# Graph network and slice attention on one core: the tail behind the last aggregation step is rearranged

## Chip, cores, metric

The kernel runs on one core of one Trainium2 chip. Its time is the device time of the execution in microseconds. The engines are TensorE (PE), VectorE (DVE), ScalarE (ACT), GpSimd (POOL) and the DMA queues, of which SyncE (SP) starts some.

## The reference

There are 2500 nodes with 256 features and 40000 edges of 8 types, sorted by destination.

```python
# two relational graph layers on layernorm(x), with a relu between
xW = jnp.einsum('ni,rio->rno', x, W); msg = xW[edge_type, src]
agg = jax.ops.segment_sum(msg, dst, num_segments=num_nodes)
h = agg + x @ self_w + b
# then, on layernorm of the result, 8 heads of 64, 64 slices
slice_weights = softmax((x_mid @ W_slice + b_slice) / temp)          # per node and head
slice_token = einsum('bhnc,bhng->bhgc', fx_mid, slice_weights) / (slice_norm + 1e-05)
q, k, v = slice_token @ W_q, slice_token @ W_k, slice_token @ W_v
attn = softmax(einsum('bhgc,bhkc->bhgk', q, k) * SCALE)
out_slice = einsum('bhgk,bhkc->bhgc', attn, v)
out = x + einsum('bhgc,bhng->bhnc', out_slice, slice_weights) @ W_out + b_out
```

## The kernel before

Nodes are taken in 20 tiles of 128, from the last to the first, so that step 19 works on node tile 0. Since destinations are dense at low node numbers, the steps have very unequal numbers of edges: the last of them has the most.

Layer 1 and layer 2 each have a gather on GpSimd (L362 to L368): 313 chunks of 128 edges, each one indirect DMA of message rows into one of 20 slots of a ring. A slot is taken again when TensorE has counted it free (`ring_free`, L364). SyncE turns the landings into a count in order (`landed`, L311 to L314). TensorE sums a chunk into its tile by products with a one-hot matrix (`add_rows`, L989), four chunks at a time and then singly (`add_tile`, L1001).

In layer 2, step i is followed on TensorE by `weigh(i - 1)` (L976): transposes of the normalized rows of tile i - 1, `slices(i - 2)` (the slice sums and the transposes of the weights, L954) and `logits(i - 1)` (L945). VectorE does `second(i)` (L759: sum, layernorm) and then `weights(i - 1)` (L771: bias, maximum, subtraction, sum, reciprocal, product, addition into `swsum`, with ScalarE's exponential between). ScalarE copies the transposed rows and the transposed weights (`save_swT`, L501) into SBUF. Behind the last step (L1046) come weigh(18), weigh(19) and slices(19) (L1048 to L1050).

The tail (from L1053) is one chain over all engines: the norm (L1055), slice tokens (L1061), q, k and v (L1066), scores (L1073), vo = v times W_out (L1079), the softmax on VectorE and ScalarE (L815 to L826), attention transposed (L1083), its product with vo into `mix` (L1090). Heads are kept in pairs, 64 rows each; the products of a pair are two products of 64 x 64. The output stage is a loop over 20 tiles: ScalarE copies a tile's weights out of swT (L542), TensorE multiplies them with `mix` in four products (L1100), VectorE adds the residual in `base` (L839) and then b_out (L841), and SyncE sends the tile (L326). Two buffers of each.

## Time and profile before

| | us |
|---|---|
| median of 3 runs | 1140.46 |
| lowest, highest | 1139.34, 1141.75 |
| profiled execution | 1139.83 |
| its span | 1138.1 |
| TensorE busy | 849.8 (75%) |
| GpSimd busy | 725.4 (64%) |
| VectorE busy | 457.8 (40%) |
| ScalarE busy | 296.7 (26%) |

The busy shares are means over a tables stage, layer 1, layer 2 (from about 640 us on) and the tail (from about 1047 us on), and say little of any one of them. The time is that of an execution; the span reaches from the first to the last instruction of its profile, and the rest lies around it.

### The profile page before, as it was taken

The page shows a single profiled execution, that of the slowest core. Times are in us where ns is not written, and L with a number is a line of the kernel's source. Part 1 is how long each engine was busy: PE and PEld are TensorE (multiplying, and loading weights), DVE is VectorE, ACT ScalarE, POOL GpSimd, SP SyncE. Part 2 cuts the span into 40 slices and gives each one's busy share as a digit, 9 for nine tenths or more (in the row PEclk, how much of TensorE's full clock was granted, in tenths as well). Part 3 has the DMA queues.
Part 4 walks back from the last instruction along what each step waited for, and adds up shares of the span by engine and source line. Part 5 has one row for each costly group of instructions (what it writes and reads, how often), then busy time and mean ns, then how long its engine had stood idle before and what let it go on. Part 6 is the DMA issues. An engine that isn't in the chain of part 4 may idle for free.

```text
span 1138.1 us, 14161 instructions
## 1 busy us (share of the span) xinstructions
PE 849.8 (75%) x3161; PEld 443.2 (39%) x3190; DVE 457.8 (40%) x845; ACT 296.7 (26%) x532; POOL 725.4 (64%) x730
## 2 busy tenths in 40 slices
PE   5699999578888888886755478777776667456588
PEld 3344444234444444442321134444443333223357
DVE  2778888435545444442200235443323221000424
ACT  2255555313323222321100123332222111000132
POOL 2256666577777777777777177777777777775000
PEclk9899999879999999999856688997888776565779
DMA  5244444668878887887755355555555555555002
GB/s 163 105 180 180 184 189 184 226 198 262 260 252 248 255 276 235 270 264 237 215 158 157 118 156 155 152 154 157 154 156 156 157 155 158 156 158 153 1 18 72
DMA packets 81127, 201.56 MB, mean 177 GB/s; under 512 B 16104, under 2 KB 30044, under 8 KB 81084
## 3 DMA queue, kind: packets, MB, share of 16 engines
q0 software_dynamic: 40064, 123.12, 38.2%
q1 hardware_dynamic: 22948, 40.84, 10.0%
q10 hardware_dynamic: 18072, 37.11, 8.8%
q8 instruction: 18, 0.29, 0.1%
q14 instruction: 25, 0.20, 0.1%
HBM read 135.53 MB, written 65.47 MB: 177 GB/s over the span
## 4 chain that ended last, share of the span: by engine, by line
PE 35%; POOL 22%; DMA 22%; issue 19%; DVE 2%; ACT 1%; POOLq 0%; SPq 0%; ACTq 0%; DVEq 0%; PEldq 0%
DMA ring<-msg,idx 20%; POOL ring L366 13%; PE agg L995 9%; POOL area L374 8%; PE c L887 6%; PE agg L997 4%; PE t L958 4%; PE c L1100 3%; PE t L998 2%; PE c L951 2%; DMA msg<-area 1%; PE self L882 1%; PE tr L942 1%; PE c L962 1%; PE t L1090 0%
## 5 line engine op out<-in xcount | busy, mean ns | idle before, releaser
L366 POOL DMA_INDIRECT ring<-msg,idx x626 | 606.5, 969 | 218.1 <-issue 133.7
L887 PE MATMUL c<-area,xT 128*128 128x512 f32 x640 | 303.2, 610 | 24.4 <-DVE area L614 24.4
L995 PE MATMUL agg<-ring,onehot 128*128 x996 | 190.0, 335 | 131.8 <-SPq L314 120.2
L995 PEld LDWEIGHTS agg<-ring,onehot 128*128 x996 | 105.5, 106 | 218.3 <-issue 192.1
L887 PEld LDWEIGHTS c<-area,xT 128*128 128x128 f32 x640 | 118.6, 195 | 152.1 <-issue 90.8
L374 POOL TENSOR_TENSOR area<-area 128x512 bf16<-128x512 f32 x80 | 114.6, 1433 | 99.0 <-ACT area L434 99.0
L997 PE MATMUL agg<-ring,onehot 128*128 x304 | 128.0, 431 | 61.3 <-SPq L314 50.7
L430 ACT CAST area<-c 128x512 bf16<-128x512 f32 x160 | 92.8, 580 | 218.5 <-PE c L887 190.5
L614 DVE TENSOR_TENSOR area<-c,area 128x512 f32<-128x512 f32 x160 | 110.1, 688 | 97.4 <-ACT area L430 96.2
L434 ACT CAST area<-area 128x512 bf16<-128x512 f32 x160 | 99.3, 621 | 74.8 <-DVE area L614 73.2
L998 PE MATMUL t<-ring,onehot 128*128 x332 | 99.9, 301 | 23.9 <-SPq L314 21.2
L762 DVE TENSOR_TENSOR base<-agg,base 128x256 f32<-128x256 f32 x20 | 8.5, 424 | 221.4 <-PE agg L995 221.4
L997 PEld LDWEIGHTS agg<-ring,onehot 128*128 x332 | 33.9, 102 | 154.1 <-issue 145.9
L425 ACT ACTIVATE std<-mv,eps 128x1 f32<-128x1 f32 x40 | 11.8, 294 | 298.4 <-DVE mv L594 298.4
L726 DVE TENSOR_TENSOR base<-agg,base 128x256 f32<-128x256 f32 x20 | 8.5, 425 | 197.6 <-PE t L998 197.6
L623 DVE TENSOR_TENSOR onehot<-node_no,seg 128x512 bf16 (+5 forms) x54 | 71.3, 1320 | 0.9
L958 PE MATMUL t<-sw,xn 128*128 128x512 f32 x80 | 52.7, 797 | 9.2 <-DVE sw L786 9.2
L619 DVE TENSOR_TENSOR area<-area 128x512 bf16<-128x512 f32 x80 | 55.0, 688 | 1.8 <-ACT area L434 1.3
L420 ACT COPY xT<-tr 128x256 f32<-128x256 f32 x60 | 22.1, 368 | 116.4 <-PE tr L942 116.2
L882 PE MATMUL self<-wself,xT 128*128 128x256 f32 x160 | 44.4, 402 | 1.5 <-ACT xT L420 1.4
L951 PE MATMUL c<-wlog,xT 128*128 128x512 f32 x80 | 38.7, 606 | 1.9 <-ACT xT L420 1.8
L882 PEld LDWEIGHTS self<-wself,xT 128*128 128x128 f32 x160 | 31.2, 200 | 21.1 <-issue 10.8
(161 smaller groups left out, 608.4 us busy)
## 6 DMA issues: line engine op xcount, KB each, us to landing
msg<-area SPq DMA_DIRECT2D x80, 384.0 KB, 2.3
msg<-area ACTq DMA_DIRECT2D x80, 384.0 KB, 4.1
ring<-msg,idx POOLq DMA_INDIRECT x626, 3.1
xin<-in_x SPq DMA_DIRECT2D x19, 128.0 KB, 2.2
xin<-in_x ACTq DMA_DIRECT2D x19, 128.0 KB, 3.9
out<-onehot SPq DMA_DIRECT2D x19, 128.0 KB, 1.7
area<-in_L_gnn_W ACTq DMA_DIRECT2D x2, 1024.0 KB, 10.3
area<-in_L_gnn_W SPq DMA_DIRECT2D x2, 1024.0 KB, 7.4
```

Source lines behind the costliest of these rows:

```text
L366: nc.gpsimd.indirect_dma_start(ring[:, c % RING, :], None, (msg1, msg2)[layer], bass.IndirectOffsetOnAxis(ap=idx[:, at:at + 1].bitcast(u32 ...
L374: nc.gpsimd.tensor_tensor(out=parts[:, c, :, 2, :], in0=resid[:, c % 2, :].rearrange("p (r d) -> p r d", r=2), in1=parts[:, c, :, 1, :], o ...
L430: nc.scalar.copy(parts[:, c, :, 0, :], chunk[c % 2][:, :].rearrange("p (r d) -> p r d", r=2)).then_inc(hi_ready, 1)
L434: nc.scalar.copy(parts[:, c, :, 1, :], resid[:, c % 2, :].rearrange("p (r d) -> p r d", r=2)).then_inc(mid_ready, 1)
L614: nc.vector.tensor_tensor(out=left[c % 2], in0=chunk[c % 2][:, :].rearrange("p (r d) -> p r d", r=2), in1=parts[:, c, :, 0, :], op=ALU.sub ...
L623: nc.vector.tensor_tensor(out=onehot[:, bass.ds(first, n), :], in0=node_no[:, :].rearrange("p (a n) -> p a n", a=1).to_broadcast([P, n, P] ...
L882: last = mm(bank["self"][:, 0:D], xT[:, par, k, :], wself[:, k, :], start=(k == 0), stop=(k == K2 - 1))
L887: last = mm(chunk[c % 2][:, :], xT[:, par, k, :], wrel[:, k, c * CW:(c + 1) * CW], start=(k == 0), stop=(k == K2 - 1))
L958: mm(bank[f"t{m}"][:, :], xn[:, i % 2, m * P:(m + 1) * P], sw[:, :], start=False, stop=True, skip_group_check=True)
L995: last = mm(aggs[i % 2], hot, rows(part * D, (part + 1) * D), start=False, stop=True, skip_group_check=True)
L997: mm(hi_mid[i % 2], hot, rows(0, 2 * D), start=False, stop=True, skip_group_check=True)
L998: last = mm(low_sum[i % 2], hot, rows(2 * D, 3 * D), start=False, stop=True, skip_group_check=True)
```

## The change

The rounds of layer 2 are reordered in their last two steps: TensorE does weigh(18) ahead of step 19's sums and slices(18) behind them, then only the transposes, logits and slices of tile 19. VectorE does weights(18) ahead of second(19). ScalarE's order follows. b_out is added in `second`, into `base`, behind the normalization of each tile (it has its own wait for the load of b_out). The copies of the tail are shared out between ScalarE and VectorE. v and the attention are written as block-diagonal 128 x 128 pairs into an area that GpSimd sets to zero ahead of gather 80 of layer 2, so that a pair is one product. The output stage is unrolled, TensorE reads the weights from swT itself, and one addition is left on VectorE.

```diff
@@ -166,16 +166,17 @@
         ttn = cut(ringf, K2, HG)
         rnorm, cnorm = cut(ringf, HP, G), cut(ringf, HP, G)
         tokC = cut(ringf, HP, G)
-        qkvT = [cut(ringf, HP, G) for _ in range(3)]
+        qkT = [cut(ringf, HP, G) for _ in range(2)]
         att = cut(ringf, HP, G)
         attT = cut(ringf, HP, P)
-        vo = cut(ringf, H, D)
+        vo = cut(ringf, HP, D)
         amax, asum = cut(ringf, HP), cut(ringf, HP)
         assert at[0] <= RING * ROW // 2
         wfx = onehot[:, 48:64, :].rearrange("p s n -> p (s n)").bitcast(f32).rearrange("p (k m) -> p k m", k=K2)
         wout = onehot[:, 64:80, :].rearrange("p s n -> p (s n)").bitcast(f32).rearrange("p (a m) -> p a m", a=HP)
         mix = onehot[:, 0:16, :].rearrange("p s n -> p (s n)").bitcast(f32).rearrange("p (a d) -> p a d", a=HP)
-        swTile = onehot[:, 16:32, :].rearrange("p s n -> p (s n)").bitcast(f32).rearrange("p (b a n) -> p b a n", b=2, a=HP)
+        pair_area = onehot[:, 16:32, :].rearrange("p s n -> p (s n)").bitcast(f32).rearrange("p (b a n) -> p b a n", b=2, a=HP)
+        vT_pair, att_pair = pair_area[:, 0, :, :], pair_area[:, 1, :, :]
         res = onehot[:, 32:48, :].rearrange("p s n -> p (s n)").bitcast(f32)[:, 0:2 * D].rearrange("p (b d) -> p b d", b=2)
 
 
...
-        VO_BANKS, MIX_BANKS = ("agg0", "tr", "self", "c1"), ("t0", "t1")
+        VO_BANKS, MIX_BANKS = ("agg0", "tr"), ("t0", "t1")
@@ -320,16 +321,12 @@
             sp.dma_start(wfx, W_fx.rearrange("(k p) m -> p k m", p=P)).then_inc(ld_tail, 16)
             sp.dma_start(wout, W_out.rearrange("(a p) m -> p a m", p=P)).then_inc(ld_tail, 16)
 
-            with sp.Fori(0, NT // 2 - 1) as jj:
-                for par in range(2):
-                    sp.wait_ge(out_ready, jj * 2 + par + 1)
-                    sp.dma_start(out[bass.ds((jj * 2 + par) * P, P), :], res[:, par, :]).then_inc(res_sent[par], 16)
-            sp.wait_ge(out_ready, NT - 1)
-            sp.dma_start(out[(NT - 2) * P:(NT - 1) * P, :], res[:, 0, :]).then_inc(res_sent[0], 16)
-            sp.wait_ge(out_ready, NT)
-            sp.dma_start(out[N - TAIL:N, :], res[0:TAIL, 1, :]).then_inc(res_sent[1], 16)
+            for j in range(NT):
+                rows = TAIL if j == NT - 1 else P
+                sp.wait_ge(out_ready, j + 1)
+                sp.dma_start(out[j * P:j * P + rows, :], res[0:rows, j % 2, :]).then_inc(res_sent[j % 2], 16)
             for par in range(2):
-                sp.wait_ge(res_sent[par], 16 * (NT // 2 + 1))
+                sp.wait_ge(res_sent[par], 16 * (NT // 2))
 
 
         @block.gpsimd
@@ -362,6 +359,8 @@
                 for c in range(ET):
                     if c >= RING:
                         pool.wait_ge(ring_free, layer * ET + c - RING + 1)
+                    if layer and c == 4 * RING:
+                        nc.gpsimd.memset(pair_area, 0.0).then_inc(pairs_set, 1)
                     at = ET - 1 - c
                     nc.gpsimd.indirect_dma_start(
                         ring[:, c % RING, :], None, (msg1, msg2)[layer],
@@ -513,33 +512,31 @@
 
             root(NT)
             for i in range(1, NT):
-                root(NT + i)
+                if i < NT - 1:
+                    root(NT + i)
                 weigh(i - 1)
-            weigh(NT - 1)
+            root(2 * NT - 1)
+            save_swT(NT - 2)
+            save_xT(3 * NT - 1, 0)
+            act.wait_ge(logit_ready, NT)
+            nc.scalar.activation(logit[:, :], logit[:, :], ACT.Exp).then_inc(exp_ready, 1)
             save_swT(NT - 1)
 
             act.wait_ge(sums_done, 1)
-            for m in range(K2):
-                nc.scalar.copy(ttn[:, m, :], bank[f"t{m}"][:, :]).then_inc(ttn_ready, 1)
+            nc.scalar.copy(ttn[:, 0, :], bank["t0"][:, :]).then_inc(ttn_ready, 1)
             act.wait_ge(qkv_mm, 1)
-            for n3, name in enumerate(("agg0", "tr", "self")):
-                nc.scalar.copy(qkvT[n3], bank[name][:, 0:HP * G].rearrange("p (a g) -> p a g", a=HP)).then_inc(qkv_saved, 1)
+            nc.scalar.copy(qkT[0], bank["agg0"][:, 0:HP * G].rearrange("p (a g) -> p a g", a=HP)).then_inc(qkv_saved, 1)
+            act.wait_ge(pairs_set, 1)
+            for h2 in range(2):
+                rows = slice(h2 * G, (h2 + 1) * G)
+                nc.scalar.copy(vT_pair[rows, :, rows], bank["self"][rows, 0:HP * G].rearrange("p (a g) -> p a g", a=HP)).then_inc(qkv_saved, 1)
             act.wait_ge(score_ready, 1)
             nc.scalar.activation(att, att, ACT.Exp, scale=SCALE).then_inc(score_exp, 1)
             act.wait_ge(vo_mm, 1)
-            for h2 in range(2):
-                for half in range(2):
-                    nc.scalar.copy(vo[0:G, 4 * half + h2:4 * half + h2 + 3:2, :],
-                                   bank[VO_BANKS[2 * h2 + half]][0:G, :].rearrange("p (h d) -> p h d", h=2)).then_inc(vo_saved, 1)
+            for half, name in enumerate(VO_BANKS):
+                nc.scalar.copy(vo[:, 2 * half:2 * half + 2, :], bank[name][:, :].rearrange("p (a d) -> p a d", a=2)).then_inc(vo_saved, 1)
             act.wait_ge(mix_mm, 1)
-            for half, name in enumerate(MIX_BANKS):
-                nc.scalar.copy(mix[:, 2 * half:2 * half + 2, :], bank[name][:, :].rearrange("p (a d) -> p a d", a=2)).then_inc(mix_saved, 1)
-
-            with act.Fori(0, NT // 2) as jj:
-                for par in range(2):
-                    j = jj * 2 + par
-                    act.wait_ge(out_mm, j + 1)
-                    nc.scalar.copy(swTile[:, par, :, :], swT[:, :, bass.ds(j * P, P)]).then_inc(tile_copied, 1)
+            nc.scalar.copy(mix[:, 0:2, :], bank["t0"][:, :].rearrange("p (a d) -> p a d", a=2)).then_inc(mix_saved, 1)
 
 
         @block.vector
@@ -765,7 +762,10 @@
                 if i > 1:
                     dve.wait_ge(swT_done, i - 1)
                 normalize(NT + i, rows, i % 2)
-
+                dve.wait_ge(xn_ready, NT + i + 1)
+                nc.vector.tensor_tensor(out=rows, in0=rows, in1=b1_bo[:, :], op=ALU.add).then_inc(base_ready, 1)
+
+            dve.wait_ge(ld_bo, 16)
             weight_steps = Chain(dve, slice_steps)
 
             def weights(i):
@@ -790,13 +790,17 @@
                 nc.vector.tensor_tensor(out=swsum[:, :], in0=swsum[:, :], in1=sw[:, :], op=ALU.add).then_inc(swsum_steps, 1)
 
             second(0)
-            for i in range(1, NT):
+            for i in range(1, NT - 1):
                 second(i)
                 weights(i - 1)
+            weights(NT - 2)
+            second(NT - 1)
             weights(NT - 1)
 
 
             ch = Chain(dve, tail_steps)
+            dve.wait_ge(sums_done, 1)
+            nc.vector.tensor_copy(ttn[:, 1, :], bank["t1"][:, :]).then_inc(ttn_ready, 1)
             dve.wait_ge(norm_mm, 1)
             halves = [(slice(h2 * C, (h2 + 1) * C), h2) for h2 in range(2)]
             own = lambda b, rows, h2: b[rows, :].rearrange("p (a n) -> p a n", a=HP)[:, :, h2 * G:(h2 + 1) * G]
@@ -811,6 +815,8 @@
                 ch.done(nc.vector.tensor_tensor(out=tokC[rows], in0=own(bank["c0"], rows, h2), in1=cnorm[rows], op=ALU.add))
             nc.vector.tensor_tensor(out=tokC, in0=tokC, in1=rnorm, op=ALU.mult).then_inc(tok_ready, 1)
 
+            dve.wait_ge(qkv_mm, 1)
+            nc.vector.tensor_copy(qkT[1], bank["tr"][:, 0:HP * G].rearrange("p (a g) -> p a g", a=HP)).then_inc(qkv_saved, 1)
             dve.wait_ge(score_mm, 1)
             for h2 in range(2):
                 rows = slice(h2 * G, (h2 + 1) * G)
@@ -822,23 +828,21 @@
             dve.wait_ge(score_exp, 1)
             ch.done(nc.vector.tensor_reduce(out=asum, in_=att, axis=AX.X, op=ALU.add))
             ch.done(nc.vector.reciprocal(asum, asum))
-            nc.vector.tensor_tensor(out=att, in0=att, in1=asum.rearrange("p (a n) -> p a n", n=1).to_broadcast([P, HP, G]),
-                                    op=ALU.mult).then_inc(att_ready, 1)
+            dve.wait_ge(pairs_set, 1)
+            for h2 in range(2):
+                rows = slice(h2 * G, (h2 + 1) * G)
+                nc.vector.tensor_tensor(out=att_pair[rows, :, rows], in0=att[rows],
+                                        in1=asum[rows].rearrange("p (a n) -> p a n", n=1).to_broadcast([G, HP, G]), op=ALU.mult).then_inc(att_ready, 1)
             dve.wait_ge(attT_mm, 1)
-            nc.vector.tensor_copy(attT[0:G, :, :], bank["agg1"][0:G, :].rearrange("p (a n) -> p a n", a=HP)).then_inc(attT_saved, 1)
-
-            dve.wait_ge(ld_bo, 16)
-            nc.vector.sem_inc(out_added, 2)
-            for par in range(2):
-                nc.vector.sem_inc(res_sent[par], 16)
-            with dve.Fori(0, NT // 2) as jj:
-                for par in range(2):
-                    j = jj * 2 + par
-                    dve.wait_ge(res_sent[par], (jj + 1) * 16)
-                    dve.wait_ge(out_mm, 2 + j + 1)
-                    nc.vector.tensor_tensor(out=res[:, par, :], in0=bank[f"c{par}"][:, 0:D], in1=tile_at(base, j), op=ALU.add).then_inc(out_added, 1)
-                    dve.wait_ge(out_added, j + 3)
-                    nc.vector.tensor_tensor(out=res[:, par, :], in0=res[:, par, :], in1=b1_bo[:, :], op=ALU.add).then_inc(out_ready, 1)
+            nc.vector.tensor_copy(attT, bank["agg1"][:, :].rearrange("p (a n) -> p a n", a=HP)).then_inc(attT_saved, 1)
+            dve.wait_ge(mix_mm, 1)
+            nc.vector.tensor_copy(mix[:, 2:4, :], bank["t1"][:, :].rearrange("p (a d) -> p a d", a=2)).then_inc(mix_saved, 1)
+
+            for j in range(NT):
+                if j > 1:
+                    dve.wait_ge(res_sent[j % 2], 16 * (j // 2))
+                dve.wait_ge(out_mm, j + 1)
+                nc.vector.tensor_tensor(out=res[:, j % 2, :], in0=bank[f"c{j % 2}"][:, 0:D], in1=base[:, j, :], op=ALU.add).then_inc(out_ready, 1)
 
 
         @block.tensor
@@ -1043,10 +1047,16 @@
             pe.reg_mov(at, AHEAD)
             pe.wait_ge(agg_free, NT)
             for i in range(NT):
+                if i == NT - 1:
+                    weigh(i - 1)
                 add_tile(1, i)
-                if i:
+                if i == NT - 1:
+                    slices(i - 1)
+                elif i:
                     weigh(i - 1)
-            weigh(NT - 1)
+            pe.wait_ge(xn_ready, 2 * NT)
+            transpose_rows(3 * NT - 1, xn[:, (NT - 1) % 2, :])
+            logits(NT - 1)
             slices(NT - 1)
 
 
@@ -1065,40 +1075,33 @@
             for name, to in (("q", "agg0"), ("k", "tr"), ("v", "self")):
                 last = mm(bank[to][:, 0:HP * G], bd[name][:, :], tok, start=True, stop=True)
             last.then_inc(qkv_mm, 1)
-            pe.wait_ge(qkv_saved, 3)
-            qT, kT, vT = qkvT
+            pe.wait_ge(qkv_saved, 4)
+            qT, kT = qkT
             for h2 in range(2):
                 rows = slice(h2 * G, (h2 + 1) * G)
                 for a in range(HP):
                     last = mm(bank[f"t{h2}"][rows, a * G:(a + 1) * G], qT[rows, a, :], kT[rows, a, :], start=True, stop=True)
             last.then_inc(score_mm, 1)
 
-            for h2 in range(2):
-                rows = slice(h2 * G, (h2 + 1) * G)
-                for a in range(HP):
-                    last = mm(bank[VO_BANKS[2 * h2 + a // 2]][0:G, (a % 2) * D:(a % 2 + 1) * D], vT[rows, a, :], wout[rows, a, :], start=True, stop=True)
+            for a in range(HP):
+                last = mm(bank[VO_BANKS[a // 2]][:, (a % 2) * D:(a % 2 + 1) * D], vT_pair[:, a, :], wout[:, a, :], start=True, stop=True)
             last.then_inc(vo_mm, 1)
-            pe.wait_ge(att_ready, 1)
+            pe.wait_ge(att_ready, 2)
             for a in range(HP):
-                last = nc.tensor.transpose(bank["agg1"][0:G, a * P:(a + 1) * P], att[:, a, :], ident[:, :])
+                last = nc.tensor.transpose(bank["agg1"][:, a * P:(a + 1) * P], att_pair[:, a, :], ident[:, :])
             last.then_inc(attT_mm, 1)
             pe.wait_ge(attT_saved, 1)
-            pe.wait_ge(vo_saved, 4)
-            for h2 in range(2):
-                rows = slice(h2 * G, (h2 + 1) * G)
-                for a in range(HP):
-                    last = mm(bank[MIX_BANKS[a // 2]][rows, (a % 2) * D:(a % 2 + 1) * D], attT[0:G, a, rows], vo[0:G, 2 * a + h2, :], start=True, stop=True)
+            pe.wait_ge(vo_saved, 2)
+            for a in range(HP):
+                last = mm(bank[MIX_BANKS[a // 2]][:, (a % 2) * D:(a % 2 + 1) * D], attT[:, a, :], vo[:, a, :], start=True, stop=True)
             last.then_inc(mix_mm, 1)
             pe.wait_ge(mix_saved, 2)
-            pe.sem_inc(out_mm, 2)
-            with pe.Fori(0, NT // 2) as jj:
-                for par in range(2):
-                    j = jj * 2 + par
-                    pe.wait_ge(tile_copied, j + 1)
-                    pe.wait_ge(out_added, j + 1)
-                    for a in range(HP):
-                        last = mm(bank[f"c{par}"][:, 0:D], swTile[:, par, a, :], mix[:, a, :], start=(a == 0), stop=(a == HP - 1))
-                    last.then_inc(out_mm, 1)
+            for j in range(NT):
+                if j > 1:
+                    pe.wait_ge(out_ready, j - 1)
+                for a in range(HP):
+                    last = mm(bank[f"c{j % 2}"][:, 0:D], swT[:, a, j * P:(j + 1) * P], mix[:, a, :], start=(a == 0), stop=(a == HP - 1))
+                last.then_inc(out_mm, 1)
 
 
 # ---- launch: one core; inputs and outputs as the reference has them ----
```

## Rows read from the trace of the kernel before

**Rows 1.** The page's slices: busy tenths in 40 equal parts of the span.

```profile
PE   5699999578888888886755478777776667456588
...
POOL 2256666577777777777777177777777777775000
PEclk9899999879999999999856688997888776565779
```

**Rows 2.** Groups by line, GpSimd, 640 to 1047: busy, mean ns, idle before and its releaser.

```profile
L366 POOL DMA_INDIRECT ring<-msg,idx x313 | 300.9, 961 | 118.3 <-issue 65.8 <-PE agg L995 29.2 <-DMA msg<-area 23.3
```

**Rows 3.** The chain that ended last, from 1047: start us, us, what.

```profile
1047.59 0.43 PE tr L942 x2
1048.02 2.68 PE t L958 x4
1050.69 0.44 PE c L962 x4
1051.13 1.73 PE c L951 x4
1052.88 0.70 DVE logit L774
...
1057.42 3.78 PE t L958 x4
...
1064.58 0.70 DVE logit L774
...
1084.66 1.34 PE agg L1079 x3
...
1088.53 2.04 ACT ring L532 x4
1090.70 5.36 PE t L1090 x16
...
1097.38 0.63 ACT onehot L542
1098.05 36.27 PE c L1100 x160
...
1134.91 0.43 DVE onehot L841
```

**Rows 4.** Windows of the tail: length, busy (instructions) of PE, PEld, DVE, ACT, POOL, clock, DMA.

```profile
1090.60:1096.10 5.50, 5.34 (x16) 2.68 (x16) 0.00 (x0) 0.02 (x1) 0.00 (x0) 0.52 0.00 0
...
1098.00:1101.60 3.60, 3.55 (x10) 2.95 (x11) 0.00 (x0) 0.51 (x1) 0.00 (x0) 0.58 0.00 0
1101.60:1134.40 32.80, 32.70 (x152) 28.45 (x150) 16.14 (x38) 11.12 (x18) 0.00 (x0) 1.00 0.21 72
```

**Rows 5.** Timeline at step 19's start: start us, us, engine, line, operation, count.

```profile
963.99 0.27 PE L937 MATMUL agg<-zeros 128*128 128x256 bf16 x1
...
964.19 0.69 DVE L774 TENSOR_TENSOR logit<-c,blog 128x512 f32<-128x512 f32 x1 [1.11 <-PE c L951]
...
967.98 0.69 DVE L786 TENSOR_TENSOR sw<-logit,hsum 128x512 f32<-128x512 f32 x1
```

**Rows 6.** Groups by line: TensorE from 963.9 to 1047.1, GpSimd from 978.7 on.

```profile
L995 PE MATMUL agg<-ring,onehot 128*128 x215 | 46.7, 385 | 36.5 <-SPq L314 35.5 <-issue 0.8
L366 POOL DMA_INDIRECT ring<-msg,idx x52 | 49.1, 945 | 15.8 <-issue 8.8 <-PE agg L995 7.0
```

**Rows 7.** Timeline of GpSimd, the first microseconds.

```profile
0.82 0.20 POOL L338 MEMSET bd_s<- 128x128 f32 x1 [0.29 <-POOLq L1114]
...
2.91 0.52 POOL L346 MEMSET swsum<- 128x512 f32 x1
```

**Rows 8.** Timeline around a long gather.

```profile
723.53 0.69 DVE L790 TENSOR_TENSOR swsum<-swsum,sw 128x512 f32<-128x512 f32 x1
723.60 1.45 POOL L366 DMA_INDIRECT ring<-msg,idx  x1 [0.30 <-issue]
```

**Rows 9.** Timeline of the attention's scaling.

```profile
1087.69 0.42 DVE L825 TENSOR_TENSOR ring<-ring 128x256 f32<-128x256 f32 x1
```

More of the change, by code:

```diff
@@ L214, in rgcn_slice_attention @@
          sums_done, norm_mm, ttn_ready, tok_mm, tok_ready, qkv_mm, qkv_saved, score_mm, score_ready, score_exp, att_ready, attT_mm, attT_saved,
[L215 to L217 removed]
+         vo_mm, vo_saved, mix_mm, mix_saved, pairs_set, out_mm, out_ready) = (sems[name] for name in names)
+        VO_BANKS, MIX_BANKS = ("agg0", "tr"), ("t0", "t1")
         past = {e.engine: sem(f"past_{n}") for n, e in (("pool", nc.gpsimd), ("act", nc.scalar), ("dve", nc.vector))}
```

3 lines of the change are left out of this document (1 added, 2 removed).

## The prediction, made before the changed kernel was run

> **What bounds the kernel now.** I read the page's slices first. Over layer 2, the second half of the span up to slice 37, GpSimd is at 7 in every slice and the clock row wanders between 5 and 9; then GpSimd stops and a tail of two and a half slices follows [rows 1]. So there are two regimes, and a change in one is priced differently from a change in the other.
>
> In layer 2 the gather sets the pace. The grouping of GpSimd's instructions has 313 gathers with 300.9 us busy and, apart from the 23.3 us before the first, 0.30 us between two: one per 0.95 + 0.30 = 1.25 us [rows 2]. TensorE waits for landed rows, so its other work, VectorE's and ScalarE's are free there as long as the ring doesn't fill. What delays a gather moves the end one for one.
>
> Behind the last step everything is a chain. The chain of waits shows it: last-step sums end at 1047.59, a softmax round of tile 18 (logits ready 1052.88, its slice sums at 1057.42), a second one for tile 19 (logits ready 1064.58), tokens and attention (to 1097.38), output (from 1098.05, 36.27 us), last addition 1134.91 [rows 3]. The windows of stages give the granted clock there: 0.52 while the mixed values are made and 0.58 over the first output tile, nearly all of it at the lower level of 1.2 GHz, and 1.00, 2.4 GHz, for the rest of the output stage [rows 4].
>
> **One softmax round fewer.** The change makes the weights of tile 18 while tile 19's edges are still being gathered; behind the last step stay tile 18's slice products and one whole round. Old distance from round to round: 1064.58 - 1052.88 = 11.70 us. New order on TensorE from 1047.59: slice products and transposes of tile 18 (2.68 + 0.44, the time from 1048.02 to 1051.13), transpose of xn (0.43), copy of xT behind the copy of swT, logits 1.73. The copies are 0.58 and 0.35 on ScalarE behind 1051.13; I take 0.6 that isn't hidden by the transpose. That is 1047.59 + 2.68 + 0.44 + 0.43 + 0.6 + 1.73 = 1053.5, rounded up to 1053.7 for the hand-overs. VectorE's normalization of tile 19 no longer waits for a slice product and ends near 1050, hidden; on ScalarE its square root stands behind the exponential of tile 18, which now lies some 70 us back. So the only logits of the tail are ready at 1053.7 instead of 1064.58: -10.9 us. The bounds are the clock: the same three products took 1052.88 - 1047.59 = 5.3 us behind the last step, but 1064.58 - 1057.42 = 7.2 us in the second round, so -9.0 to -11.7.
>
> What it costs at the start of tile 19: TensorE begins step 19 at 964.0; now it must first wait for the weights of tile 17, made between 964.19 and 968.68, before slice products and logits of tile 18 [rows 5]. With the 7.2 us of the slow round it begins tile 19 at 968.7 + 7.2 = 975.9 instead of 964.0. Is the ring full by then? 52 gathers start from 978.72 on, so that one is number 313 - 52 = 261 counted from 0 [rows 6]. Tile 19's 215 recorded products, three a chunk, are 72 chunks with one record missing, so 241 chunks were free before it. Slot 261 needs 242. It becomes free some 0.8 us after 975.9, and the gather is issued at 978.72: 2 us of slack, then TensorE frees chunks faster than one per 1.25 us. Cost nothing; if the slack fails, each us late is a us at the end.
>
> **Memset on GpSimd.** It stands in front of gather 80 of layer 2, bare on the path. Not in the trace at this size; 128 x 128 took 0.20 and 128 x 512 took 0.52, so 0.83 ns a column and 0.95 us for 1024 [rows 7]. Bounds: 0.5 (the half-size one) and 1.9 (two of the last and a lost gap twice). +0.95.
>
> **b_out in layer 2.** The 20 additions are 128 x 256, 0.42 us on VectorE. That engine is idle most of layer 2, so its own time is free. But the gathers are not independent of VectorE: a gather that normally takes 0.95 took 1.45 us beside the addition into swsum, and the sum over all 313 is 300.9 - 313 x 0.945 = 5.1 us too long [rows 2, 8]. In the places I looked at, the long ones stood beside an operation with both operands in SBUF; there are 54 of those at 0.69 us (lines 776, 786 and 790, 18 times each in the gather), 37 us. The wait for b_out's load, which ScalarE starts at the end of layer 1, is met long before. By busy time the new 19 x 0.42 = 8.0 us cost 1.1; as a residual wait falls with the square of the length, 0.7. Tile 18's round, moved into the gather, adds 3 x 0.69 = 2.1 us of the same kind, 0.3. Together +1.1, bounds 0 and 2.5. The Trainium skill (SBUF — State Buffer, the section on the shared port pair's practical consequences) says that tensor_tensor has no 2-port mode and with both inputs in SBUF contends only with GpSimd instructions that read SBUF, and infers that descriptor generation is spared; by it this term is 0 and the sum 1.1 lower. Rows 8 speak against the inference.
>
> **Softmax and attention.** The engines that copy q, k and v: ScalarE still has three copies (q and two halves of v), k goes beside them, no gain. The norm chain on VectorE stays, and its new copy of ttn fits before the norm product. The attention is scaled in two halves, +0.45 (the whole took 0.42) [rows 9]; four transposes of 128 x 128 instead of 128 x 64, +0.4 at the lower clock. These end near the time at which the four vo copies (2.04 from 1088.53) used to end, so the mixing starts when it did, within 0.3. The value products fit before the weights are ready: eight passes at 0.44 (below) from 1084.66 end at 1088.2.
>
> Mixing: 16 half-size passes took 5.36 us, 0.335 each [rows 3]. The full-size pass at the lower clock is 3.55 / 8 = 0.44 (the first output tile) [rows 4]; eight are 3.5: -1.8. Here the Trainium skill (TensorE: Matmul & The Clock Gate, Part 3) speaks against the change: matmuls at different tile positions run concurrently in the array, so 64 x 64 pairs cost little more than one. Were they fully concurrent here they would have taken 3.5 us and the term would be 0; 5.36 shows only part of it.
>
> Then, from the mixing's end at 1096.1 to the first output product at 1098.05: 2.0 us, two copies of mix and one of swT in a row. Now one copy of mix on each of two engines, 0.6 to 0.7, with a hand-over 0.8: -1.2.
>
> **Output.** A tile of eight passes takes 32.80 / 19 = 1.73 us, TensorE busy 32.70 of 32.80 [rows 4]. The copies of swT ran beside it, so dropping them gives nothing; the stage stays bound by its products. The first tile took 3.6 at the lower clock. The 128-wide mixing products are denser work than the 64-wide ones, which ran 5 us without the clock rising, so I expect the rise earlier: between 0 and 1.9, I take -1.0. After the last product there is one addition instead of two: -0.46.
>
> **The sum** is made against the profiled execution, 1139.83 us, of which 1138.1 is the span. -10.9 + 0.95 + 1.1 - 1.8 - 1.2 + 0.2 (the uncertain start of the mixing) - 1.0 - 0.46 = -13.1. That gives 1126.7; this execution was 0.63 below the median of the three, so 1127.3. Adding up all good ends of the terms gives about 1123.5, all bad ends 1131.5.
>
> **Rivals.** (a) The ring fills while TensorE waits for the weights of tile 17. The slack is 2 us only; against it: even the slow round ends before 978.7. Were TensorE 4 us late, 2 us reach the end: 1129.3. (b) VectorE's additions block the gather more than in proportion, each of the 19 by its full 0.42: 8 us instead of 0.8, so 1134.5. For: single gathers lengthened by 0.5. Against: most swsum additions did no harm. (c) The round doesn't leave the tail, because tile 18's logits or weights still end behind the last step: then only the other terms are left, -2.2 us, and the time is 1138.2. Against: 70 us of gathers stand between. (d) Slower than before: the clock. The output is 20 tiles at 1.73 only at the full clock; at half of it a tile is 3.45. If waiting for `out_ready` per tile, or the hand-over before it, kept the clock low, each slow tile would cost 1.73 and from 8 tiles on the gain is gone; all 19 give 1127.3 + 32.8 = 1160. For: 5 us of mixing didn't raise it; against: the output is gapless now, and the new wait for tile j - 2's addition (0.42) is met some 1.3 us before the tile between is through.
>
> **Chances.** Forecast (1124 to 1130) 0.75, (a) 0.08, (b) 0.06, (c) 0.02, (d) 0.02, the rest for better clocks or hand-overs, down to 1121. Range 1123.3 to 1130.8. A measurement can tell about 0.2%, 2.3 us: faster 0.96, same 0.02, slower 0.02.
>
> **What would show it.** In the new profile: one pair of sums and exponential behind the last step, at about 1055; 313 gathers in layer 2 at 1.25 us with one gap of a us at number 80, none of more than 0.5 beside tile 19's start; eight mixing passes of 0.44; output tiles of 1.73; the end of the gather some 2 us later than now. It is wrong if the gather ends over 4 us later, or if the low clock reaches past the second output tile.

## The result, and the profile after

The changed kernel takes 1123.78 us (median of 4, 1120.13 to 1126.06) against 1139.90 (median of 4, 1136.15 to 1141.75) of the kernel before: ratio 0.986, 95% interval 0.9823 to 0.9897. The forecast was 1127.3, range 1123.3 to 1130.8. It is right in direction and range, and 3.5 us short of the size. The profiled execution took 1120.13, its span is 1118.4: 19.7 us less than the 1138.1 of before.

The gather of layer 2, by groups of lines on GpSimd from 640 to 1047 us, answers to [rows 2]:

```profile
L365 POOL DMA_INDIRECT ring<-msg,idx x313 | 301.0, 962 | 118.0 <-issue 65.4 <-PE agg L999 29.5 <-DMA msg<-area 23.1
L363 POOL MEMSET onehot<- 128x1024 f32 x1 | 1.0, 970 | 0.0
```

From the first gather's start to the last one's are 395.95 us (645.00 to 1040.95), against 395.00 before (647.41 to 1042.41). The first gather of layer 2 came 2.4 us earlier than before; the change touches nothing ahead of it, and over all profiles of this study that start lies anywhere from 645.0 to 653.7. So it is scatter of the program's first 650 us, and from here on the parts of the tail are compared by distances, not by times.

The chain that ended last, after (start us, us, what), answers to [rows 3]:

```profile
1046.09 2.39 PE t L962 x4
1048.48 0.45 PE c L966 x4
...
1048.96 0.59 ACT area L503
1049.54 0.28 ACT xT L419
...
1049.87 2.00 PE c L955 x4
...
1051.89 0.70 DVE logit L774
...
1056.43 3.78 PE t L962 x4
1060.21 0.85 PE c L966 x4
...
1067.09 0.70 PE agg L1076 x2
...
1076.03 0.67 PE agg L1091 x4
```

One round stands there, not two. The windows of the tail (length, busy and instructions of PE, PEld, DVE, ACT, POOL, then clock and DMA) answer to [rows 4]: mixing, first output tile, the other nineteen.

```profile
1077.40:1079.50 2.10, 2.00 (x8) 1.44 (x8) 0.01 (x2) 0.00 (x1) 0.00 (x0) 1.00 0.00 0
1079.50:1080.20 0.70, 0.00 (x0) 0.00 (x0) 0.69 (x1) 0.58 (x1) 0.00 (x0) 1.00 0.00 0
1080.20:1082.30 2.10, 2.06 (x10) 1.82 (x11) 0.02 (x1) 0.00 (x0) 0.00 (x0) 1.00 0.00 0
1082.30:1115.20 32.90, 32.81 (x152) 28.41 (x150) 8.04 (x19) 0.00 (x0) 0.00 (x0) 1.00 0.23 76
```

The granted clock is 1.00 (2.4 GHz) over mixing and first tile, where it was 0.52 and 0.58 in [rows 4]. Put against the prediction, term by term, with VectorE's read of the last sums (1047.63 before, 1046.13 after) as the tail's zero:

| term, us | forecast | first two profiles |
|---|---|---|
| one round: read of the last sums to the tail's last logits | -10.9 | 5.76 instead of 16.95: -11.2 |
| gathers, first to last start (memset, b_out) | +2.05 | +0.95 |
| last slice products to mixing | +0.2 | 21.03 instead of 21.58: -0.55 |
| mixing | -1.8 | 2.01 instead of 5.36: -3.35 |
| mixing to first output product | -1.2 | 0.77 instead of 1.99: -1.2 |
| first output tile | -1.0 | 2.04 instead of 3.59: -1.55 |
| the other nineteen | 0 | 32.94 instead of 32.81: +0.1 |
| behind the last product | -0.46 | 3.18 instead of 3.65: -0.5 |
| start of the gather, no part of the change | 0 | -2.4 |

The measured column adds up to the 19.7 us. Without the last line it is 17.3, against 13.1 forecast.

### The profile page after: what moved, and what is told of

It reads as the page before. It is cut to its first block, busy times and chain, and to the rows that moved or that the text cites. A ratio compares the mean times of both kernels' runs of the same rounds, so it can differ in the third digit from the quotient of the medians.

```text
span 1118.4 us, 13889 instructions
## 1 busy us (share of the span) xinstructions
PE 834.9 (75%) x3174; PEld 435.0 (39%) x3174; DVE 460.1 (41%) x849; ACT 282.6 (25%) x508; POOL 726.3 (65%) x731
## 4 chain that ended last, share of the span: by engine, by line
PE 34%; DMA 24%; POOL 20%; issue 18%; DVE 3%; ACT 1%; POOLq 0%; SPq 0%; ACTq 0%; DVEq 0%
DMA ring<-msg,idx 22%; POOL ring L365 11%; PE agg L999 8%; POOL area L373 8%; PE c L891 7%; PE agg L1001 5%; PE c L1103 3%; PE t L962 3%; DMA msg<-area 2%; PE c L955 2%; PE t L1002 2%; PE self L886 1%; PE tr L946 1%; PE c L966 1%; PE agg L941 0%
## 5 line engine op out<-in xcount | busy, mean ns | idle before, releaser
L999 PE MATMUL agg<-ring,onehot 128*128 x996 | 187.2, 330 | 132.8 <-SPq L315 122.4
L1001 PE MATMUL agg<-ring,onehot 128*128 x332 | 138.0, 429 | 82.3 <-SPq L315 71.3
L962 PE MATMUL t<-sw,xn 128*128 128x512 f32 x80 | 45.4, 697 | 9.3 <-DVE sw L786 9.3
```

The source lines that it names most:

```text
L962: mm(bank[f"t{m}"][:, :], xn[:, i % 2, m * P:(m + 1) * P], sw[:, :], start=False, stop=True, skip_group_check=True)
L999: last = mm(aggs[i % 2], hot, rows(part * D, (part + 1) * D), start=False, stop=True, skip_group_check=True)
L1001: mm(hi_mid[i % 2], hot, rows(0, 2 * D), start=False, stop=True, skip_group_check=True)
```

## Experiments

**The round alone.** The kernel before with the new order of its last two rounds on all three engines, nothing else:

```diff
             for i in range(NT):
+                if i == NT - 1:
+                    weigh(i - 1)
                 add_tile(1, i)
-                if i:
+                if i == NT - 1:
+                    slices(i - 1)
+                elif i:
                     weigh(i - 1)
-            weigh(NT - 1)
+            pe.wait_ge(xn_ready, 2 * NT)
+            transpose_rows(3 * NT - 1, xn[:, (NT - 1) % 2, :])
+            logits(NT - 1)
             slices(NT - 1)
```

> The kernel before with the order of its last two rounds alone changed: the weights of tile 18 are made while the edges of tile 19 are gathered. No memset, no block-diagonal pairs, b_out still added in the output stage. If the round is the main part of the gain, as the prediction had it, the only logits behind the last step are ready about 5.8 us after the last sum is read by VectorE, instead of 16.95, so about 11 us less in the span, 1129 us. If the ring fills while TensorE waits for the weights of tile 17, the gathers of layer 2 take longer than the 395.0 us from first to last start of before, by up to 2 us. If the round had only been replaced by another wait, the distance from that read to the first output product (50.4 us before) stays above 45.

Measured 1129.88 us (median of 6; 1139.33 before, of 11), ratio 0.9919, interval 0.9892 to 0.9945: 9.5 us less, with 6 to 12 in the interval. The last logits are ready 6.05 us after the read of the last sums (1050.95 to 1057.00), and from that read to the first output product are 39.5 us instead of 50.4: the 10.9 us of the forecast. The gathers take 395.25 us (395.00 before), so the ring didn't fill. The clock over the mixing and the first tile is low, as before:

```profile
1083.20:1088.50 5.30, 5.22 (x16) 2.64 (x16) 0.00 (x0) 0.00 (x0) 0.00 (x0) 0.52 0.00 0
1088.50:1090.40 1.90, 0.00 (x0) 0.00 (x0) 0.00 (x0) 1.68 (x4) 0.00 (x0) 0.50 0.00 0
1090.40:1094.00 3.60, 3.54 (x9) 2.88 (x10) 0.00 (x0) 0.53 (x2) 0.00 (x0) 0.54 0.00 0
```

**The changed kernel again, the pairs undone, the copies back.** Three kernels beside the same runs of before. The second has

```diff
-            for a in range(HP):
-                last = mm(bank[MIX_BANKS[a // 2]][:, ...], attT[:, a, :], vo[:, a, :], start=True, stop=True)
+            for h2 in range(2):
+                rows = slice(h2 * G, (h2 + 1) * G)
+                for a in range(HP):
+                    last = mm(bank[MIX_BANKS[a // 2]][rows, ...], attT[0:G, a, rows], vo[0:G, 2 * a + h2, :], start=True, stop=True)
```

with the same for vo, the four copies of vo, one copy of v and the attention scaled in one operation. The third has

```diff
+                nc.scalar.copy(swTile[:, j % 2, :, :], swT[:, :, j * P:(j + 1) * P]).then_inc(tile_copied, 1)
...
-                    last = mm(bank[f"c{j % 2}"][:, 0:D], swT[:, a, j * P:(j + 1) * P], mix[:, a, :], ...)
+                    last = mm(bank[f"c{j % 2}"][:, 0:D], swTile[:, j % 2, a, :], mix[:, a, :], ...)
```

> The changed kernel unchanged, for the clock. If the denser 128-row products raise the clock by themselves, value products, mixing and first output tile run again mostly at the higher level: mixing 2.0 us, first output tile about 2.0. If it was where the clock's steps happened to fall against the program, at least one of them is at the lower level this time (mixing 3.5, first tile 3.5) and the time from VectorE's read of the last sums to the first output product, 34.1 us in the first profile, is 1 to 3 us longer.

> The changed kernel with the 64-row products for vo and for the mixed values back, four copies of vo, one copy of v, attention scaled in one operation. Theory of the sum: eight full passes instead of sixteen half ones are what saves, 1.8 us at the same clock, and the four vo copies cost about another 1: the span grows by 2 to 4 us. The rule that small products at different positions run concurrently: the mixing would take no longer than with pairs at the same clock, so under 1 us. Theory that the gain lay in the clock alone: mixing is as slow as before (5.4 us) only where the granted clock over it is near 0.5, and the window over it tells which.

> The changed kernel, but ScalarE copies each tile of the stored weights into one of two buffers and the output products read these, as before. If the copy is hidden but for the first one, the time from the mixed values to the first output product grows by 0.3 to 0.7 us and a tile stays at 1.73 us: 1124 to 1125. If products that read the large array directly were faster or slower to load, a tile would differ from 1.73 us; 0.1 us a tile would be 2 us.

| | median us | read of last sums to first output product | mixing | clock there | first tile |
|---|---|---|---|---|---|
| changed, first profile | 1123.78 | 34.1 | 2.01 | 1.00 | 2.04 |
| changed, again | 1123.58 | 34.5 | 2.01 | 1.00 | 2.0 |
| pairs undone | 1128.67 | 37.7 | 5.36 | 0.51 | 3.8 |
| copied weights | 1124.39 | 34.9 | 2.01 | 1.00 | 2.0 |

The copies of swT cost the one that nothing covers, 0.5 us (1.27 us from the mixing's end to the first output product, 0.78 in the repeat), and no tile changes: dropping them is worth what the forecast said, next to nothing. The pairs are worth 3.2 us up to the first output product and 1.8 in the first tile, 5 us in the median, where the forecast had 1.8 + 1.0. (0.3 of the 3.2 us stand ahead of the mixing, where the four copies of vo end last.) Much of the rest is clock: the three profiles with pairs have it at the higher level here, and the three with half-size products (before, the round alone, pairs undone) at the lower. This is the clock over mixing and first tile with the pairs undone:

```profile
1080.90:1086.30 5.40, 5.34 (x16) 2.69 (x16) 0.00 (x0) 0.00 (x0) 0.00 (x0) 0.51 0.00 0
...
1087.10:1090.70 3.60, 3.60 (x9) 2.85 (x10) 0.00 (x0) 0.00 (x0) 0.00 (x0) 0.50 0.00 0
```

**What keeps the clock: width or pause?** TensorE pauses ahead of its mixing products. In the timeline of the kernel with the pairs undone (idle time in brackets) they wait 1.65 us for the copies of vo, in the changed kernel 0.78:

```profile
1080.96 5.35 PE L1099 MATMUL t<-ring 64*64 64x256 f32 x16 [1.65 <-ACT ring L537]
```

```profile
1076.03 0.66 PE L1091 MATMUL agg<-ident,onehot 128*128 128x128 f32 x4 [0.76 <-DVE onehot L834]
1077.46 2.00 PE L1096 MATMUL t<-ring 128*128 128x256 f32 x8 [0.78 <-DVE ring L837]
```

So one more kernel puts only the value products back into 64 x 64, sixteen on the diagonal positions (TensorE's quadrants for rows and outputs 0 to 63, and for both 64 to 127), with two copies and both pauses short:

```diff
-            for a in range(HP):
-                last = mm(bank[VO_BANKS[a // 2]][:, ...], vT_pair[:, a, :], wout[:, a, :], ...)
+            for h2 in range(2):
+                rows = slice(h2 * G, (h2 + 1) * G)
+                for a in range(HP):
+                    last = mm(bank[VO_BANKS[a // 2]][rows, ...], vT64[rows, a, :], wout[rows, a, :], ...)
```

> The changed kernel with only the value products back in their 64 x 64 form: sixteen passes on the diagonal positions, written so that the two copies of vo and the paired mixing stay as they are. In four profiles of paired kernels the clock was at the higher level over the mixing (2.0 us) and the first output tile (2.05); with the half-size products it was at the lower one (5.3 and 3.6). If the value products' width keeps the clock up, the mixing here takes 3.5 us and the first tile 2.0 to 3.6: 1.5 to 3 us more than the changed kernel. If it was the pause ahead of the mixing (1.65 us with the four copies of vo, 0.78 with two), which is still short here, both stay at 2.0 and the tail is as long as the changed kernel's, 34.1 to 34.5 us from the read of the last sums to the first output product.

Measured 1123.42 us (median of 4), 34.1 us to the first output product, and the clock stays up:

```profile
1080.60:1082.60 2.00, 1.99 (x8) 1.44 (x8) 0.00 (x0) 0.00 (x0) 0.00 (x0) 1.00 0.00 0
1083.40:1085.40 2.00, 2.00 (x9) 1.79 (x10) 0.00 (x0) 0.00 (x0) 0.00 (x0) 1.00 0.00 0
```

So wide value products aren't needed for it. That the short pause is what keeps the clock up doesn't follow from one profile: two other kernels with wide products and short pauses had it down over the mixing (below); the expectation leaves them out. Pairing v buys nothing that could be measured: the same layout of vo comes from half-size products.

**Filling the waits.** The changed kernel with products of zeros into an unused bank:

```diff
             logits(NT - 1)
+            pe.wait_ge(agg_free, 2 * NT - 1)
+            for _ in range(30):
+                zero(aggs[0], True)
             slices(NT - 1)
...
             last.then_inc(tok_mm, 1)
+            for _ in range(16):
+                zero(aggs[0], True)
```

> The changed kernel with 30 products of zeros (bf16, 256 columns) into an unused bank while TensorE waits for the last softmax round, and 16 more while it waits for VectorE's reciprocals. If it is the pause that takes the clock down, the slice products of tile 19 run at the higher level: 1.9 us instead of 3.78, the transposes 0.44 instead of 0.85, the norm 0.45 instead of 0.9, q, k and v 1.2 instead of 2.3: 3 to 4 us less in the tail. If products of zeros don't count for the clock, nothing changes but that they take twice as long and end behind the weights, so up to 2 us more.

The slice products of tile 19 fall from 3.78 to 1.98 us, their transposes from 0.85 to 0.44, the scores from 1.62 to 0.98. But the mixing takes 3.65 us, at 0.55:

```profile
1079.70:1081.90 2.20, 0.22 (x2) 0.00 (x0) 1.56 (x5) 1.49 (x3) 0.00 (x0) 1.00 0.00 0
...
1083.40:1087.10 3.70, 3.63 (x8) 2.52 (x8) 0.03 (x1) 0.04 (x1) 0.00 (x0) 0.55 0.00 0
```

Scores and value products at the full clock end earlier, so TensorE stands for 2 us behind them, and the clock is down when the mixing runs. Up to the mixing 3.6 us are gained, as expected, and 1.6 are lost in it: from the last logits to the first output product are 26.4 us instead of 28.4. The median, 1126.67 (of 4, 1122.79 to 1127.64; ratio 0.9888, interval 0.9845 to 0.993), shows no gain. In the profiled execution, the slowest of the four, the gather of layer 2 had begun at 653.7, 8.7 us later than in the changed kernel's; of the other three no profile tells.

**Is the ring the limit while TensorE is away?** (rival a)

```diff
-                c.done(nc.vector.tensor_reduce(out=hmax[:, :], in_=heads(logit[:, :]), axis=AX.X, op=ALU.max))
+                for _ in range(21 if i == NT - 3 else 1):
+                    c.done(nc.vector.tensor_reduce(out=hmax[:, :], in_=heads(logit[:, :]), axis=AX.X, op=ALU.max))
```

> The changed kernel with 20 repetitions of the maximum over 128 x 512 in the round of tile 17, 0.72 us each, so that its weights are 14.4 us late and TensorE begins the sums of tile 19 some 14.4 us later. In the first profile of the changed kernel TensorE begins them at 971.3 and the gather that needs a slot from them is due at 977.3, so the slack is about 5.6 us. If the ring's 20 slots are the limit, the gathers stop for about 9 us there, and take 405 us from first to last start; the end moves by the same. If the ring isn't the limit, 396.5 and nothing moves. A single long wait of a gather for TensorE, at gather 261, would show the former.

One gather waits, number 261 as was named, for 11.4 us where 0.3 is usual (9 were expected); the gathers take 406.6 us and the single time is 1133.59:

```profile
976.87 0.94 POOL L365 DMA_INDIRECT ring<-msg,idx  x1 [0.30 <-issue]
989.23 0.94 POOL L365 DMA_INDIRECT ring<-msg,idx  x1 [11.41 <-PE agg L1000]
```

The mechanism of rival (a) is real, but the changed kernel doesn't reach it. TensorE began the sums of tile 19 at 988.4 here, 17.1 us later, and 11.1 us were lost. In the changed kernel it began them at 971.3, while the gather that needs its slot was issued at 977.2: 6 us of slack, which the difference of 17.1 and 11.1 gives too, not 2. The forecast had taken slice products and logits at the slow level, 7.2 us; they took 5.6 (965.7 to 971.3).

**What do VectorE's additions do to the gather?** Five more behind each b_out addition, results unused; in the second kernel one operand of each comes from PSUM.

```diff
...
+                for _ in range(5):
+                    more.done(nc.vector.tensor_tensor(out=wself[:, 0, :], in0=b2_all[:, :], in1=b1_bo[:, :], op=ALU.add))
```

> The changed kernel with five more additions of 128 x 256 behind each b_out addition on VectorE, both operands in SBUF, result unused: 95 more while layer 2 is gathered. Theory from the two first profiles: a gather that starts while VectorE works on two operands from SBUF lasts until that operation ends and 0.82 us more; the chance that one starts within such an operation and early enough is (0.42 - 0.13) / 1.25 = 0.23 and the mean extension 0.15, so 0.034 us an operation, 3.2 us in all: the gathers take 398 to 401 us from first to last start (396.5 in the repeated profile). In proportion to busy time, as the prediction had it, 5 us more. If VectorE shut the gather out for whole operations, up to 40 more. If additions are harmless, 396.5.

> The same five additions, but one operand of each is read from PSUM. If it is the second operand from SBUF that holds a gather up, the gathers stay at 396.5 +- 0.5 us, however the run with two operands from SBUF comes out. If VectorE's mere activity or its writes into SBUF do it, both runs lengthen them alike.

| | first to last gather start, us | single time |
|---|---|---|
| changed kernel, two profiles | 395.95, 396.54 | |
| five more, both operands in SBUF | 398.20 | 1125.76 |
| five more, one operand in PSUM | 397.01 | 1127.56 |

The kernels without added operations lie between 395.95 and 397.11 where the rest of layer 2 is the changed kernel's, so 398.20 stands out, at the low end of what was expected, and 397.01 doesn't. The single times say nothing. Single gathers decide it: of those that began in one of the five additions with at least 0.2 us of it to go, 7 of 8 lasted over 1.0 us with both operands in SBUF, and none of 16 with one in PSUM. The timeline of the changed kernel shows the rule: the gather ends about 0.8 us behind the end of the operation.

```profile
772.05 0.69 DVE L790 TENSOR_TENSOR swsum<-swsum,sw 128x512 f32<-128x512 f32 x1
772.16 1.40 POOL L365 DMA_INDIRECT ring<-msg,idx  x1 [0.30 <-issue]
...
783.71 0.42 DVE L766 TENSOR_TENSOR base<-base,b_bo 128x256 f32<-128x256 f32 x1
783.86 1.09 POOL L365 DMA_INDIRECT ring<-msg,idx  x1 [0.30 <-issue]
```

772.05 + 0.69 = 772.74 and the gather ends at 773.56; 783.71 + 0.42 = 784.13 and it ends at 784.95. Only a gather that starts within the operation is hit. Of the 4382 gathers of layer 2 in the 14 profiles, 313 lasted over 1.0 us. Every one of these began during an operation of VectorE and ended 0.81 to 0.83 us behind its end. Nearly all of these operations have two operands of full size in SBUF. The exception is the normalization (`tensor_scalar`, one such operand and two values per row, all in SBUF): 11 of the 62 gathers that began with at least 0.2 us of it to go. None was held by the maximum and the sum over the weights (236 such gathers) or by an addition that reads PSUM (148).

The inference of the Trainium skill (SBUF — State Buffer, Who interferes with whom) that such additions spare descriptor generation is not borne out. Its plain statement, that an operation with two inputs from SBUF contends with a GpSimd instruction that reads SBUF, fits these traces if the gather's reading of its indices, which lie in SBUF, is such a read; that wasn't tested.

**A better version.** First the memset on VectorE, between the weights of tile 18 and `second(19)`:

```diff
-                    if layer and c == 4 * RING:
-                        nc.gpsimd.memset(pair_area, 0.0).then_inc(pairs_set, 1)
...
             weights(NT - 2)
+            dve.wait_ge(ring_free, ET + 3 * RING + 1)
+            nc.vector.memset(pair_area, 0.0).then_inc(pairs_set, 1)
             second(NT - 1)
```

> The changed kernel with the memset of the pairs' area on VectorE, between the weights of tile 18 and the sums of tile 19, where VectorE is idle for some 70 us, instead of on GpSimd ahead of a gather. If the memset is bare on the gather's path there, its 0.97 us go: 395.4 to 395.7 us from first to last gather start instead of 396.5, and 1 us in the time, which the timed runs can hardly show. If the gathers had slack, 396.5 stays. If the memset on VectorE blocks a gather in its turn, that gather is 1 us long and nothing is won.

The gathers take 395.53 us, below all six profiles with the memset on GpSimd and nothing else changed in layer 2 (395.95 to 397.11), and 1121.95 is the median (of 5), ratio 0.9845, interval 0.9822 to 0.9868. Then also the norm on TensorE, ahead of each tile's slice products, without swsum:

```diff
+                norm = mm(bank["self"][:, :], ones[:, :], sw[:, :], start=(i == 0), stop=True, skip_group_check=True)
...
-                nc.vector.tensor_tensor(out=swsum[:, :], in0=swsum[:, :], in1=sw[:, :], op=ALU.add).then_inc(swsum_steps, 1)
```

> memset_dve, and the norm is summed on TensorE in each step (ones times the weights, 128 x 512, added in an unused bank), so that VectorE's addition into swsum is gone from layer 2 and, in the tail, the norm is ready ahead of the slice products; the transposes of tile 19 come behind the slice products' end mark. If the swsum additions hold gathers up as the traces show (1.9 to 3.6 us of gathers lengthened while one of them ran), the gathers take 392.5 to 394 us. In the tail the norm chain runs beside the slice products, and tokens wait for the sums instead: from the weights of tile 19 to q, k and v 8.8 to 9.5 us instead of 10.7. Together 3 to 5 us faster than the changed kernel. If the holds only move to other operations by the phase, the gathers stay at 395.5.

From the weights of tile 19 to q, k and v are 9.5 us instead of 10.7, as expected. But the norm's product of tile 18 now stands in front of the last logits, which come 6.9 us after the read of the last sums instead of 5.8 to 6.1, and that takes most of it back. The gathers stay at 395.51 with 19 of the worst additions gone: a miss. 9 of the 10 gathers that began in a b_out addition are now long, where it was 3 of 3 with the memset moved and 4 of 6 in the first profile of the changed kernel. And behind a pause of 2.03 us the clock was at the lower level, mixing 3.79 us, so to the first output product are 34.6 us:

```profile
1081.99 0.73 PE L1090 MATMUL agg<-ident,onehot 128*128 128x128 f32 x4 [2.03 <-DVE onehot L831]
```

```profile
1083.50:1087.30 3.80, 3.78 (x8) 2.50 (x8) 0.00 (x0) 0.00 (x0) 0.00 (x0) 0.50 0.00 0
```

Median 1123.45 (of 5, 1119.71 to 1130.25), ratio 0.9838, interval 0.9814 to 0.9861: not the 3 to 5 us less than the changed kernel that were expected.

Last, 30 products of zeros in the last round's wait and 8 behind the value products:

> norm_pe with 30 products of zeros while TensorE waits for the last round and 8 behind the value products. In the run filled, the first kind took the slice products from 3.78 to 1.98 us, and the mixing fell back to 3.65. If that fall came from the pause in the softmax, the 8 products mend it and the tail is 2 to 3 us shorter than norm_pe's; if it is where the clock's steps fall, mixing or first output tile is slow again and the gain is 1 us or less.

The mixing is back at 2.01 us, the first output product comes 32.3 us after the read of the last sums, 2.3 less than in the kernel without them. Median 1120.55 (of 6, 1117.91 to 1127.02), ratio 0.9831, interval 0.9804 to 0.9858. It has the lowest median of all, 3 us under the changed kernel, but the intervals overlap. Two kinds of products of zeros were added at once, so the one behind the value products isn't shown to be what mended the mixing. The gathers, again without the additions into swsum, take 395.50 us.

## Why the prediction was right, and where it was short

The round: right in place, mechanism and size, 10.9 forecast, 11.2 in the profile of the changed kernel and 10.9 in that of the round alone. TensorE's wait for the weights of tile 17 cost nothing, as said; its slack was put too low.

The memset: right, 0.95 forecast. The two gathers around it start 2.08 us apart, where 1.25 is usual, so 0.83:

```profile
746.19 0.95 POOL L365 DMA_INDIRECT ring<-msg,idx  x1 [0.30 <-PE agg L999]
747.13 0.97 POOL L363 MEMSET onehot<- 128x1024 f32 x1
748.27 0.95 POOL L365 DMA_INDIRECT ring<-msg,idx  x1 [0.17 <-issue]
```

Taking it off GpSimd gave 0.4 to 1.0 us back against the two profiles of the changed kernel (395.95 and 396.54 to 395.53).

"b_out in layer 2", +1.1: probably too much. The mechanism is there; the size is smaller and no larger than the scatter. Against the gathers of the round alone (395.25), the changed kernel without its 0.83 is at 395.1 and 395.7, so b_out with the round costs 0 to 0.5 us, and up to 1.0 by the highest of the other kernels that keep this part (397.11). Rival (b), 8 us, is excluded. The direct hits of the b_out additions are 0.6 us in the profile (four gathers of 1.09), but other operations hit less. The sum over all gathers was 4.8 us before and 4.9 and 5.5 in the two profiles of the changed kernel, and without the additions into swsum it was still 5.0. The forecast priced the term by busy time, as if gathers and additions met at random. It also held against rival (b) that most additions into swsum did no harm. That was misread: in the trace of before 13 of the 18 lengthened a gather, by 3.6 us together. That a hit shifts the gathers against VectorE's next operations, so that one hit replaces another, is my reading and wasn't tested.

The mixing and the first tile: the step that fell short is "the full-size pass at the lower clock ... eight are 3.5". The number of passes was right; the clock of [rows 4], 0.52, was carried over as if it were given. At the higher clock eight passes took 2.0 us. So of the 3.35 us, 1.9 are the products (5.36 to 3.45 at the same, lower clock, from the two kernels named below) and 1.45 the clock. Over all profiles of the study it is this (higher level, H, or lower, L, over the mixing, then over the first tile), with the longest pause of TensorE between the value products and the mixing:

| kernels | longest pause, us | mixing | first tile |
|---|---|---|---|
| before, round alone, pairs undone | 1.65 | L | L |
| norm on TensorE | 2.0 | L | L |
| filled | 2.0 | L | H |
| changed (twice), copied weights, half-size values, memset on VectorE, five more (both in SBUF), norm filled | 0.8 to 1.2 | H | H |
| late weights, five more (one in PSUM) | 0.8 to 0.9 | L | H |

With a pause of 1.65 us or more the mixing was slow five times of five, with short ones twice of nine. In those two it took 3.43 and 3.46 us, the 3.5 of the forecast, with the same tail as the changed kernel; so the same products behind the same pauses take 2.0 or 3.5 us, and the forecast named only the worse of them. This row is the mixing's window in one of the two, the kernel with the operand in PSUM:

```profile
1083.40:1087.00 3.60, 3.46 (x8) 2.27 (x8) 0.05 (x2) 0.04 (x1) 0.00 (x0) 0.56 0.00 0
```

Nor does a long pause take the clock down everywhere: in the kernel "norm filled" TensorE stood for 2.22 us ahead of the slice tokens, and the clock stayed at 1.00.

The first tile was at the higher level in all nine with short pauses: -1.55, inside the 0 to -1.9 that were given. The reason given for it, denser products in the mixing, isn't shown: norm on TensorE, with paired mixing behind a long pause, lost the first tile. For the mixing the pause fits more of the profiles (12 of 14, the width of its products 10), but no run took the pause alone away, so how much of the 3 us of clock (1.45 in the mixing, 1.55 in the first tile) is the pause and how much the width stays open.

The 1.9 us of the products have a rival that wasn't tried. Half-size passes at different positions did run two at a time. These are passes of the value products of before, at different rows; the two of a pair start 0.06 us apart:

```profile
1085.80 0.63 PE L1079 MATMUL tr<-onehot,ring 64*64 64x256 f32 x1
...
1086.22 0.63 PE L1079 MATMUL tr<-onehot,ring 64*64 64x256 f32 x1
1086.28 0.63 PE L1079 MATMUL self<-onehot,ring 64*64 64x256 f32 x1
```

In the mixing of before, the trace has the first four passes about 0.43 us apart, the middle eight in pairs, and the last four 0.43 us apart again. The loop issues the eight passes of one position and then the eight of the other, and only about the seam did the two positions overlap. Had all sixteen gone in pairs, they would have taken about 8 x 0.43 = 3.4 us (an estimate), as long as the paired form at that clock. Whether an order that alternates the positions does that, no run shows; so the paired form is shown to be better than this order of half-size products, and not than every order.

Softmax and attention, +0.2: -0.55. The copies of vo were named as what ends last, at 1090.57, and the new path was put level with it; its four transposes took 0.67 us at the higher clock, not the 1.0 that the lower one was given, so it is shorter.

Hand-over, output tiles and last addition: -1.2, 0, -0.46, all as forecast. Rival (c) is excluded by the round alone; rival (d), the output stage at the lower clock, never showed: no profile had it past the second tile.

Of the 4.2 us by which the first profile is better than the sum (17.3 against 13.1), 2.1 are the mixing and the first tile, 1.1 the gathers, 0.75 softmax and attention and 0.3 the round. The bad end of the sum was added up wrongly: its own bounds give 1132 to 1133, not 1131.5.

## To carry to other kernels

A stage of one chain behind a full queue is worth moving in front of it as long as the ring covers the absence: count slots and find the one transfer that waits first. Half-size products of two positions that are issued one block after the other overlapped here only at the seam; look at their starts before paying for another layout. When an edit changes the pauses of TensorE, price the short products behind them at both clock levels and give both ends to the range; the one term that was carried over at the old level was the largest error here. A transfer that GpSimd starts while VectorE works on two operands from SBUF comes late, and removing one such operation only helps if the next one isn't met instead.

## Not expected

Products of zeros in bf16 hold TensorE's clock too: 30 of them turned 3.78 us of slice products into 1.98. And speeding up one stretch may lose the clock of the next: with the scores at the full level TensorE waited 2 us for the softmax, and the mixing went from 2.01 to 3.65 us.
